# A gated block on one core: FFN operands as two fp16 halves with scales found on the chip, in place of fp32r halves, and seven of eight tiles transposed by DMA

## The chip, the core and the metric

One Trainium2 chip, one of its cores. The time is in device microseconds for one execution of the whole block; the time of a kernel is the median of its runs. A traced execution is shown as a profile: its engines are PE (TensorE; PEld is its weight loads), DVE (VectorE), ACT (ScalarE), POOL (GpSimd) and the DMA queues, most of which SP (SyncE) feeds.

## The reference

Two layers on x of shape (2, 512, 1024), in fp32. The first quantises the normalised x and a context to 8 bits and multiplies them; the second is an FFN with a base weight and eight gated low-rank experts.

```python
def _L0_xattn_ref(x1, x2, ...):
    q1 = fake_quant(x1, x1_scale, x1_zp)      # round, clip to 0..255
    q2 = fake_quant(x2, x2_scale, x2_zp)
    return jnp.matmul(q1, q2)

def _L0_ffn_ref(x, W_base, b_base, W_gate, W_thr, b_thr, A_w, B_w):
    base = jnp.einsum('bsd,od->bso', x, W_base) + b_base
    gate = jax.nn.softmax(xf @ W_gate.T, axis=-1)
    thr = jax.nn.sigmoid(xf @ W_thr + b_thr[0]) * MAX_THRESHOLD
    w = relu(gate - thr), divided by its sum
    h = jnp.einsum('nd,erd->ner', xf, A_w)
    moe = jnp.einsum('ner,ne,eor->no', h, w, B_w) * SCALING
    return base + moe
x = x + jnp.tanh(g_xattn[0]) * _L0_xattn_ref(_layernorm(x), ctx_4096, ...)
x = x + jnp.tanh(g_ffn[0]) * _L0_ffn_ref(_layernorm(x), ...)
```
(cut; the two lines on w are put in words)

## The kernel before

The 1024 rows of x are eight tiles of 128 rows; tiles 0 to 3 are batch 0, tiles 4 to 7 batch 1. There is no scheduler: each engine has its own program, written out in order by hand, and the programs meet at semaphores. An instruction that waits holds back everything behind it on its engine.

The first layer of a batch: ScalarE scales rows (`affine_q1`) and context chunks (`affine_ctx`) to 8 bits, VectorE centres them (`round_q1`, `round_ctx`), TensorE multiplies in bf16 (`product_step`, L931), VectorE adds the product to x (`add_product`, L721), and column sums for the zero points are scaled by ScalarE and added on GpSimd (`add_columns`). Batch 0 is done this way first; batch 1 stands in TensorE's order after tile 2 (`A1_AFTER = 3`: `first_half`, `second_half`), and its context is rounded between the steps of tiles 1 and 2 on VectorE.

The FFN keeps fp32 accuracy by splitting each operand into a high and a low part in fp32r: `split_hi` on ScalarE casts a transposed block from PSUM (L512), `split_lo` on VectorE subtracts (L735). All weights A, gates, W (eight row blocks) and B are turned on TensorE in half blocks of 512 columns, called flips (`flip_weights`, L1015). `early` lists A, the gates and the first two W blocks, `late` the rest; each flip has a PSUM bank, and a flip waits until the split of the one before it in that bank is read. Then per tile `combined` adds three products, high by high, high by low, low by high, for each of 8 row blocks, in three pieces of the 1162 columns (A, gates and W together):

```python
mm(o, hi, WTh[:, k, a:b], start=(k == 0), stop=False, skip_group_check=True)   # L1055
mm(o, hi, WTl[:, k, a:b], start=False, stop=False, skip_group_check=True)      # L1056
ins = mm(o, lo, WTh[:, k, a:b], start=False, stop=(k == KT - 1), ...)          # L1057
```

In tile 0 the flips `late[3:10]` stand between the row blocks of piece 0 and those of B in piece 2. After piece 0 VectorE takes the gates' largest (`gate_max`, L745), ScalarE the exponentials, VectorE the weights (`gate_weights`, to L764); TensorE flips the weighted hidden part (`flip_hw`, L1070) inside piece 2, and `moe` (L1079 to L1081) adds the experts; `finish` (L776) adds all to x on VectorE, once GpSimd has added the bias (`add_bias`, L440); SP stores the tile.

A tile's operand comes from `normalise` (ScalarE, L521, two work buffers). Tiles 0 to 4 are flipped on TensorE (`flip_ln`, L1043, eight fp32 transposes) and split as the weights are. Tiles 5 to 7 go by DMA: ScalarE parts the fp32 words into 16-bit halves (`halve`, L530), SP issues a DMA transpose, ScalarE joins the halves (`join`, L539) and casts (`joined_hi`), VectorE subtracts (`joined_lo`, L739).

## Time and profile before

| | us |
|---|---|
| three runs | 183.48, 182.09, 184.61 |
| median | 183.48 |
| span of the profiled execution, first to last instruction | 181.5 |
| TensorE busy in it | 173.8 |
| VectorE busy | 115.4 |
| ScalarE busy | 91.0 |
| GpSimd busy | 71.7 |

The span is one execution's; the runs' time also holds what lies around it. Busy time of TensorE is made of pipelined matmuls, so the step from one start or end to the next tells more than a duration.

### The profile page before, as it was taken

The page shows a single profiled execution, that of the slowest core. Times are in us where ns is not written, and L with a number is a line of the kernel's source. Part 1 is how long each engine was busy: PE and PEld are TensorE (multiplying, and loading weights), DVE is VectorE, ACT ScalarE, POOL GpSimd, SP SyncE. Part 2 cuts the span into 40 slices and gives each one's busy share as a digit, 9 for nine tenths or more (in the row PEclk, how much of TensorE's full clock was granted, in tenths as well). Part 3 has the DMA queues.
Part 4 walks back from the last instruction along what each step waited for, and adds up shares of the span by engine and source line. Part 5 has one row for each costly group of instructions (what it writes and reads, how often), then busy time and mean ns, then how long its engine had stood idle before and what let it go on. Part 6 is the DMA issues. An engine that isn't in the chain of part 4 may idle for free.

```text
span 181.5 us, 2896 instructions
## 1 busy us (share of the span) xinstructions
PE 173.8 (96%) x1058; PEld 151.0 (83%) x1058; DVE 115.4 (64%) x281; ACT 91.0 (50%) x123; POOL 71.7 (40%) x89
## 2 busy tenths in 40 slices
PE   4889999989999999999999999999999999999993
PEld 4774445769899999999954479999999999999993
DVE  0888969989887987978798564492451351351313
ACT  2389832584888945288610108042890890820300
POOL 3442004951001296185899998036500500500220
PEclk9999999999999999999999999999999999999999
DMA  5999999999340332065032000005309107102003
GB/s 219 308 394 386 389 404 412 344 353 394 111 121 0 97 134 116 4 117 162 14 88 88 0 0 0 4 0 110 121 0 177 58 0 183 50 4 116 2 0 116
DMA packets 19934, 25.39 MB, mean 140 GB/s; under 512 B 11207, under 2 KB 12615, under 8 KB 19920
## 3 DMA queue, kind: packets, MB, share of 16 engines
q1 hardware_dynamic: 19906, 25.21, 41.5%
q8 instruction: 8, 0.13, 0.3%
q14 instruction: 6, 0.05, 0.1%
q10 hardware_dynamic: 14, 0.00, 0.0%
HBM read 18.39 MB, written 4.19 MB: 124 GB/s over the span
## 4 chain that ended last, share of the span: by engine, by line
PE 89%; DVE 4%; DMA 3%; ACT 2%; ACTq 1%; issue 1%
PE bank L1055 19%; PE bank L1057 19%; PE bank L1056 19%; PE bank L931 14%; PE bank L1015 3%; DMA rt<-in_L_ffn_b_thr_dram 3%; PE bank L1043 2%; PE bank L1079 2%; PE bank L1081 2%; PE bank L1080 2%; PE bank L917 2%; PE bank L1086 1%; PE bank L991 1%; ACT WTh L512 1%; DVE q1T L655 1%; DVE q L689 1%
## 5 line engine op out<-in xcount | busy, mean ns | idle before, releaser
L1055 PE MATMUL bank<-WTh,lnTh 128*128 128x388 f32 (+3 forms) x192 | 67.2, 350 | 0.3 <-DVE lnTl L735 0.3
L1057 PE MATMUL bank<-WTh,lnTl 128*128 128x388 f32 (+3 forms) x192 | 65.1, 339 | 0.0
L1056 PE MATMUL bank<-WTl,lnTh 128*128 128x388 f32 (+3 forms) x192 | 65.0, 339 | 0.0
L1055 PEld LDWEIGHTS bank<-WTh,lnTh 128*128 128x128 f32 x192 | 36.1, 188 | 1.2 <-DVE lnTl L735 0.5
L1056 PEld LDWEIGHTS bank<-WTl,lnTh 128*128 128x128 f32 x192 | 36.2, 189 | 0.3
L1057 PEld LDWEIGHTS bank<-WTh,lnTl 128*128 128x128 f32 x192 | 36.2, 188 | 0.3
L440 POOL TENSOR_TENSOR xs<-xs,tb 128x1024 f32<-128x1024 f32 x8 | 19.3, 2408 | 39.5 <-ACT xs L494 39.5
L931 PE MATMUL bank<-q,q1T 128*128 128x512 bf16 x128 | 31.0, 389 | 0.0
L931 PEld LDWEIGHTS bank<-q,q1T 128*128 128x128 bf16 x128 | 12.6, 101 | 14.9 <-issue 1.7
L667 DVE BATCH_NORM_STATS2 st<-xs 128x6 f32<-128x512 f32 x32 | 20.9, 682 | 5.6 <-DMA xs<-in_x_dram 4.7
L434 POOL TENSOR_TENSOR xs<-xs,colbc 128x512 f32<-128x512 f32 x14 | 18.1, 1319 | 11.6 <-DVE xs L721 10.3
L776 DVE SCALAR_TENSOR_TENSOR xs<-bank,con,xs 128x250 f32<-128x250 f32 (+5 forms) x24 | 12.7, 566 | 8.9 <-PE bank L1081 5.2
L423 POOL TENSOR_TENSOR colacc<-colacc,q 128x512 f16<-128x512 f16 x12 | 15.0, 1246 | 4.1 <-DVE q L702 2.9
L552 ACT ACTIVATE gt<-bank,con 128x1 f32<-128x1 f32 x8 | 2.1, 261 | 26.0 <-DVE gt L745 26.0
L407 POOL TENSOR_TENSOR cf<-cf,mhalf 128x1 f32<-128x1 f32 x8 | 4.4, 550 | 26.4 <-DVE cf L680 26.3
L521 ACT ACTIVATE work<-xs,cf 128x1024 f32<-128x1024 f32 x8 | 10.0, 1248 | 8.5 <-POOL cf L408 8.5
L702 DVE TENSOR_SCALAR q<-q2u 128x1024 bf16<-128x1024 uint8 x16 | 13.6, 871 | 0.1
L721 DVE SCALAR_TENSOR_TENSOR xs<-bank,con,xs 128x512 f32<-128x512 f32 x16 | 11.3, 743 | 3.5 <-PE bank L931 3.4
L479 ACT ACTIVATE q1u<-xs,cf 128x1024 uint8<-128x1024 f32 x8 | 9.8, 1239 | 6.7 <-DVE q L692 3.8
L512 ACT CAST WTh<-bank 128x512 fp32r<-128x512 f32 (+1 forms) x19 | 10.1, 573 | 5.4 <-PE bank L1015 5.4
L735 DVE TENSOR_TENSOR hwTl<-bank,hwTh 128x128 fp32r<-128x128 f32 x8 | 2.3, 292 | 16.5 <-ACT hwTh L512 16.5
L735 DVE TENSOR_TENSOR WTl<-bank,WTh 128x512 fp32r<-128x512 f32 (+1 forms) x19 | 11.6, 657 | 0.8 <-ACT WTh L512 0.8
(102 smaller groups left out, 234.0 us busy)
## 6 DMA issues: line engine op xcount, KB each, us to landing
xs<-in_x_dram SPq DMA_DIRECT2D x8, 512.0 KB, 7.2
landing<-in_ctx_dram SPq DMA_DIRECT2D x8, 512.0 KB, 10.9
ring<-in_ctx_dram SPq DMA_DIRECT2D x8, 512.0 KB, 6.4
out_dram<-xs SPq DMA_DIRECT2D x7, 512.0 KB, 3.0
ring<-in_L_ffn_W_base_dram SPq DMA_DIRECT2D x4, 512.0 KB, 12.3
landing<-in_L_ffn_W_base_dram SPq DMA_DIRECT2D x4, 512.0 KB, 14.8
ring<-in_L_ffn_A_w_dram SPq DMA_DIRECT2D x1, 512.0 KB, 11.4
ring<-in_L_ffn_B_w_dram SPq DMA_DIRECT2D x1, 512.0 KB, 6.0
```

The costliest lines, as they stand in the source:

```text
L423: nc.gpsimd.tensor_tensor(colacc[:, h, :], colacc[:, h, :], tile, ALU.add).then_inc(col_added, 1)
L434: nc.gpsimd.tensor_tensor(part, part, colbc[:, h * H:(h + 1) * H], ALU.add).then_inc(cols_added, 1)
L440: nc.gpsimd.tensor_tensor(xs[:, t, :], xs[:, t, :], tb[:, :], ALU.add).then_inc(xb_ready, 1)
L512: nc.scalar.copy(hi, src).then_inc(flip_hi, 1)
L667: nc.vector.bn_stats(st[:, t, h, :], xs[:, t, h * H:(h + 1) * H]).then_inc(dve_step, 1)
L702: nc.vector.tensor_scalar(q, q2u[:, c % NU, :].rearrange("p (k n) -> p k n", k=2), -CENTRE, None, ALU.add).then_inc(q2_ready, 1)
L735: nc.vector.tensor_tensor(lo, src, hi.bitcast(F32), ALU.subtract).then_inc(flip_read, 1)
L776: nc.vector.scalar_tensor_tensor(out=part, in0=bank[3 * j + i][:, a:a + n], scalar=TGF, in1=part, op0=ALU.mult, op1=ALU.add).then_inc(out_ ...
L931: return mm(bank[prod_bank(h, m)][:, :], q1T[:, k, m * P:(m + 1) * P], q2[:, k, h * H:(h + 1) * H], start=(k == 0), stop=(k == KT - 1))
L1055: mm(o, hi, WTh[:, k, a:b], start=(k == 0), stop=False, skip_group_check=True)
L1056: mm(o, hi, WTl[:, k, a:b], start=False, stop=False, skip_group_check=True)
L1057: ins = mm(o, lo, WTh[:, k, a:b], start=False, stop=(k == KT - 1), skip_group_check=True)
```

## The change

A, gates and W, and the normalised rows, are held as two fp16 parts each instead of two fp32r parts; B and hw stay fp32r. Each of five operand groups (A, the gates, W 0 and 1, W 2 to 4, W 5 to 7) is multiplied by a scale that is found on the chip: the largest magnitude of each block is taken as it lies (`bound`: seven blocks on ScalarE, three on VectorE), gathered per group (`bound_group`), turned on TensorE (`flip_bounds`), reduced and cut to a power of two (`cut_bounds`), spread over the partitions by a small matmul (`spread_bounds`) and inverted (`make_scales`). There are three such rounds. `split_hi` and `split_lo` of these blocks then multiply by the scale and wait for it; `unscaling` on GpSimd prepares the inverse factors, which B, the gates and `finish` take up. Tiles 1 to 7 are no longer flipped on TensorE or halved: `normalise` runs twice, once in fp32 and once in fp16 (`nat` hi), VectorE subtracts (`natural_lo`), and one DMA transpose turns both parts. The pieces are 394, 384 and 384 columns (the last tile 394, 512, 256) instead of 388, 388, 386 (452, 452, 258). All loads go through one ring of 14 slots; ten small constants move from VectorE to GpSimd.

```diff
-    step = -(-WC // (2 * NP)) * 2
-    LAST = 258
+    OFF = 160 - GP
+    group_tiles = [(0, 1), (2, 3, 4), (5, 6, 7)]
+    edges = [0, 256, 640, O]
+    LAST = 256
...
-    by_dma = [t for t in range(T) if t > MT]
+    act_bounds = [("A", 0), ("W", 1), ("W", 2), ("W", 3), ("W", 4), ("W", 6), ("W", 7)]
+    dve_bounds = [("W", 0), ("gates", 0), ("W", 5)]
...
-        WTh = sb("WTh", [P, KT, WC], F32R)
+        WTh = sb("WTh", [P, KT, OFF + WC], FP16)
+        WTl = sb("WTl", [P, KT, OFF + WC], FP16)
+        nat = sb("nat", [P, 2, 2, D], FP16)
+        lnT = sb("lnT", [P, 2, 2, D], FP16)
...
             def transpose_ln(t):
+                sp.wait_ge(nat_lo, t)
+                if t >= 2:
+                    sp.wait_ge(base_part, NP * (t - 1))
+                sp.dma_start(lnT[:, t % 2, :, :].rearrange("p h (k t) -> p (h k) t", k=KT),
+                             nat[:, t % 2, :, :].rearrange("p h d -> p (h d)"), transpose=True
+                             ).then_inc(ln_transposed[t], 16)
...
+            transpose_ln(1)
             for t in range(T):
...
+                    if t == 0:
+                        transpose_ln(2)
...
+                    if 1 <= t and t + 2 < T:
+                        transpose_ln(t + 2)
...
-            for m in range(MT):
+            for m in range(MT - 1):
                 ln_coefs(0, m)
+            mark_rows()
+            constants()
+            ln_coefs(0, MT - 1)
             add_columns(0)
             ln_coefs(1, 1)
+            unscaling()
...
+            def bound(key):
+                n = act_bounds.index(key)
+                arrived(act, key)
+                if n >= 4:
+                    act.wait_ge(act_bounded, n - 3)
+                c = bound_column[key]
+                nc.scalar.activation(nat[:, n // 2 % 2, n % 2, :].bitcast(BF16), home(key), ACT.Abs,
+                                     accum_out=mx[:, c:c + 1]).then_inc(act_bounded, 1)
...
             def split_hi(key):
...
+                if key[0] in ("A", "gates", "W"):
+                    act.wait_ge(scale_ready, chain_of(key) + 1)
+                    g = scaled_by(key)
+                    nc.scalar.activation(hi, src, ACT.Copy, scale=scale_of[:, g:g + 1]).then_inc(flip_hi, 1)
...
             def normalise(t):
...
+                if t:
+                    if t >= 3:
+                        act.wait_ge(ln_transposed[t - 2], 16)
+                    else:
+                        act.wait_ge(act_bounded, len(act_bounds))
+                    nc.scalar.activation(nat[:, t % 2, 0, :], xs[:, t, :], ACT.Identity, bias=cf[:, 1, t, 4:5],
+                                         scale=cf[:, 1, t, 3:4]).then_inc(nat_hi, 1)
...
             scale_columns(0, 0)
+            bound(("A", 0))
+            bound(("W", 1))
+            bound(("W", 2))
+            bound(("W", 3))
             scale_columns(0, 1)
-            for key in early:
+            for key in early[:4]:
+                split_hi(key)
+            bound(("W", 4))
+            for key in early[4:]:
                 split_hi(key)
             normalise(0)
-            for key in [("ln", 0, 0), ("ln", 0, 1)] + late[:7]:
+            bound(("W", 6))
+            for key in [("ln", 0, 0), ("ln", 0, 1)] + late[:3]:
+                split_hi(key)
+            bound(("W", 7))
+            for key in late[3:7]:
                 split_hi(key)
             normalise(1)
...
+            def natural_lo(t):
+                dve.wait_ge(ln_ready, t + 1)
+                dve.wait_ge(nat_hi, t)
+                nc.vector.tensor_tensor(nat[:, t % 2, 1, :], work[:, t % NW, :], nat[:, t % 2, 0, :],
+                                        ALU.subtract).then_inc(nat_lo, 1)
...
             round_ctx(6)
+            bound(("W", 0))
+            bound(("gates", 0))
             row_term(0)
             round_ctx(7)
...
+            add_product(0, 0, 0)
+            bound_group(0)
+            add_product(0, 0, 1)
+            cut_bounds(0)
+            add_product(0, 0, 2)
+            add_product(0, 0, 3)
             add_column(0, 0, 0)
+            make_scales(0)
...
             add_product(0, 1, 1)
-            for key in early[4:]:
+            bound_group(1)
+            for key in early[4:6]:
                 split_lo(key)
+            cut_bounds(1)
+            split_lo(early[6])
             add_product(0, 1, 2)
+            make_scales(1)
+            bound(("W", 5))
             split_lo(("ln", 0, 0))
             split_lo(("ln", 0, 1))
...
             ln_moments(1, 1)
-            for key in late[3:10]:
+            bound_group(2)
+            split_lo(late[3])
+            cut_bounds(2)
+            split_lo(late[4])
+            make_scales(2)
+            for key in late[5:7]:
+                split_lo(key)
+            natural_lo(1)
+            for key in late[7:10]:
                 split_lo(key)
             for t in range(T):
+                if t + 1 == MT:
+                    natural_lo(MT)
                 gate_max(t)
...
                 finish(t)
+                if t + 2 < T and t + 2 != MT:
+                    natural_lo(t + 2)
...
-                    if k2 == 2 and 0 in after_tile:
-                        after_tile[0]()
+                    if b == 0 and k2 == 1:
+                        flip_bounds(0)
+                    if b == 0 and k2 == 2:
+                        spread_bounds(0)
...
-                            2: lambda: flip_early(4, 7)})
+                            2: lambda: (flip_early(4, 7), flip_bounds(1)),
+                            3: lambda: spread_bounds(1)})
...
-                if t in by_dma:
-                    pe.wait_ge(ln_lo, by_dma.index(t) + 1)
+                if t:
+                    pe.wait_ge(ln_transposed[t], 16)
+                    combined(t, 0)
                 else:
                     pe.wait_ge(flip_read, read_no["ln", t, 1] + 1)
-                combined(t, 0, late[3:10] if t == 0 else ())
+                    combined(t, 0, late[3:10], {2: lambda: flip_bounds(2), 3: lambda: spread_bounds(2)})
...
-                if t + 1 < T and t + 1 not in by_dma:
-                    flip_ln(t + 1)
```

The three steps of one round of bounds, cut:

```python
def bound_group(p):        # VectorE: waits for the group's blocks on both engines
    nc.vector.tensor_reduce(mx[:, 2 + p:3 + p], mx[:, first:first + n_blocks], AX.X, ALU.max).then_inc(bounds_ready, 1)
def flip_bounds(p):        # TensorE
    pe.wait_ge(bounds_ready, p + 1)
    for i, c in enumerate((0, 1, 2) if p == 0 else (2 + p,)):
        ins = nc.tensor.transpose(pb[0:1, i * P:(i + 1) * P], mx[:, c:c + 1], idf[:, :])
def cut_bounds(p):         # VectorE, on one partition
    dve.wait_ge(flipped, flip_no["bounds", p] + 1)
    link(nc.vector.tensor_reduce(top[0:1, 0, 0:n], src, AX.X, ALU.max))
    nc.vector.tensor_scalar(top[0:1, 1, 0:n], ..., EXPONENT_BITS, None, ALU.bitwise_and).then_inc(bounds_cut, 1)
def spread_bounds(p):      # TensorE
    pe.wait_ge(bounds_cut, p + 1)
    mm(bank[...][:, 3 * P:3 * P + n], ones_row[:, :], top[0:1, 1, 0:n], ...).then_inc(bounds_spread, 1)
def make_scales(p):        # VectorE
    dve.wait_ge(bounds_spread, p + 1)
    nc.vector.tensor_scalar(inv_scale[...], src, 1.0 / OPERAND_TOP, ..., ALU.mult, ALU.max).then_inc(bounds_read, 1)
    nc.vector.reciprocal(scale_of[...], inv_scale[...]).then_inc(scale_ready, 1)
```

## Rows read from the trace of the kernel before

**Rows 1.** page, whole span: busy time (share) and instructions; granted clock by slice
```profile
PE 173.8 (96%) x1058; PEld 151.0 (83%) x1058; DVE 115.4 (64%) x281; ACT 91.0 (50%) x123; POOL 71.7 (40%) x89
...
PEclk9999999999999999999999999999999999999999
```
**Rows 2.** windows: stretch, its length, busy PE, PEld, DVE, ACT, POOL, clock, DMA
```profile
31.00:41.00 10.00, 9.48 (x70) 6.93 (x69) 9.08 (x19) 6.78 (x13) 7.48 (x7) 1.00 0.99 354
...
136.00:150.00 14.00, 14.00 (x82) 13.96 (x81) 4.58 (x14) 8.24 (x9) 2.42 (x1) 1.00 0.35 76
```
**Rows 3.** timeline of PE, tile 1: start, duration, engine, line, operation
```profile
61.67 0.34 PE L1055 MATMUL bank<-WTh,lnTh 128*128 128x388 f32 x1
...
65.92 1.04 PE L1043 MATMUL bank<-idf,work 128*128 128x128 f32 x8
66.71 0.42 PE L1055 MATMUL bank<-WTh,lnTh 128*128 128x388 f32 x1
...
76.84 0.34 PE L1055 MATMUL bank<-WTh,lnTh 128*128 128x388 f32 x1
```
**Rows 4.** chain of work that ended last, 16-bit matmuls: start, duration
```profile
93.92 0.21 PE bank L999
94.13 8.63 PE bank L931 x40
```
**Rows 5.** groups by shape, ACT: busy and mean ns, idle before
```profile
L521 ACT ACTIVATE work<-xs,cf 128x1024 f32<-128x1024 f32 x8 | 10.0, 1248 | 8.5 <-POOL cf L408 8.5
L512 ACT CAST WTh<-bank 128x512 fp32r<-128x512 f32 x18 | 10.0, 593 | 5.4 <-PE bank L1015 5.4
...
L501 ACT ACTIVATE colbc<-bank,con 128x512 f32<-128x512 f32 x4 | 2.7, 687 | 18.3 <-PE bank L999 12.2 <-PE bank L991 6.1
```
**Rows 6.** groups by shape, DVE
```profile
L735 DVE TENSOR_TENSOR WTl<-bank,WTh 128x512 fp32r<-128x512 f32 x18 | 11.5, 681 | 0.8 <-ACT WTh L512 0.8
...
L739 DVE TENSOR_TENSOR lnTl<-ring,lnTh 128x1024 fp32r<-128x1024 f32 x3 | 3.7, 1225 | 2.0 <-ACT lnTh L545 2.0
```
**Rows 7.** timeline of DVE: first product, gates of tile 0, moments, tile 1
```profile
26.88 2.72 DVE L721 SCALAR_TENSOR_TENSOR xs<-bank,con,xs 128x512 f32<-128x512 f32 x4
...
49.92 0.15 DVE L745 TENSOR_REDUCE gt<-bank 128x1 f32<-128x8 f32 x1
...
61.64 1.28 DVE L667 BATCH_NORM_STATS2 st<-xs 128x6 f32<-128x512 f32 x2
...
63.32 1.28 DVE L667 BATCH_NORM_STATS2 st<-xs 128x6 f32<-128x512 f32 x2
...
67.15 1.53 DVE L776 SCALAR_TENSOR_TENSOR xs<-bank,con,xs 128x250 f32<-128x250 f32 x3 [0.38 <-POOL xs L440]
68.61 0.15 DVE L745 TENSOR_REDUCE gt<-bank 128x1 f32<-128x8 f32 x1
...
70.58 0.35 DVE L764 SCALAR_TENSOR_TENSOR hw<-bank,gt 128x128 f32<-128x128 f32 x1
```
**Rows 8.** timeline of ACT around 30 us
```profile
30.24 0.69 ACT L501 ACTIVATE colbc<-bank,con 128x512 f32<-128x512 f32 x1 [5.56 <-PE bank L991]
```
**Rows 9.** timeline of PE, first matmul of combined(0,1)
```profile
50.38 0.42 PE L1055 MATMUL bank<-WTh,lnTh 128*128 128x388 f32 x1
```
**Rows 10.** timeline of POOL before finish(2)
```profile
87.00 2.80 POOL L423 TENSOR_TENSOR colacc<-colacc,q 128x512 f16<-128x512 f16 x2 [2.94 <-DVE q L702]
89.76 2.39 POOL L440 TENSOR_TENSOR xs<-xs,tb 128x1024 f32<-128x1024 f32 x1
```
**Rows 11.** DMA issues, transposes of halves: count, median us to landing
```profile
ring<-ring SPq DMA_TRANSPOSE x3, 4.3
```
**Rows 12.** timeline of PEld, first product matmuls
```profile
14.05 0.15 PEld L931 LDWEIGHTS bank<-q,q1T 128*128 128x128 bf16 x1 [0.28 <-DVE q1T L655]
14.48 0.15 PEld L931 LDWEIGHTS bank<-q,q1T 128*128 128x128 bf16 x1 [0.28 <-issue]
```
**Rows 13.** waits: us in total, times, longest
```profile
PEld bank L1043 <- ACT work L521: 0.7, 1, 0.7
```

More of the change, by code:

```diff
@@ L88, in gated_block @@
         if t == 0:
-            flips += late[3:12]
-        if t + 1 < T and t + 1 not in by_dma:
-            flips += [("ln", t + 1, 0), ("ln", t + 1, 1)]
+            flips += late[3:5] + [("bounds", 2)] + late[5:12]
         flips += [("hw", t, 0)]
@@ L116, in gated_block @@
     col_sums = [k for k in flips if k[0] == "cols"]
-    reads = [k for k in flips if k[0] not in ("q1", "rows", "cols")]
+    reads = [k for k in flips if k[0] not in ("q1", "rows", "cols", "bounds")]
     split_keys = reads
@@ L324, in _ @@
             load_x(MT + 3)
-            for n in range(NS + 1, len(chunks)):
+            for n in range(CPB + 3 + O // P, len(chunks)):
                 load(n)
+            transpose_ln(1)
             for t in range(T):
@@ new lines, in bound @@
+            def bound(key):
+                c = bound_column[key]
+                if key[0] == "gates":
+                    dve.wait_ge(gflat_loaded, 2 * 16)
+                    src = gflat[:, :]
+                else:
+                    arrived(dve, key)
+                    src = home(key)
+                nc.vector.tensor_reduce(mx[:, c:c + 1], src, AX.X, ALU.max,
+                                        apply_absolute_value=True).then_inc(dve_bounded, 1)
+            def bound_group(p):
+                own = [k for k in dve_bounds if chain_of(k) == p]
+                others = [k for k in act_bounds if chain_of(k) == p]
+                dve.wait_ge(dve_bounded, dve_bounds.index(own[-1]) + 1 if own else 1)
+                dve.wait_ge(act_bounded, act_bounds.index(others[-1]) + 1)
+                first = bound_column["W", group_tiles[p][0]]
+                nc.vector.tensor_reduce(mx[:, 2 + p:3 + p], mx[:, first:first + len(group_tiles[p])], AX.X,
+                                        ALU.max).then_inc(bounds_ready, 1)
@@ L772, in finish @@
                 dve.wait_ge(xb_ready, t + 1)
-                for i, (a, c, n) in enumerate(outputs_of(t)):
+                if t == 0:
+                    dve.wait_ge(unscale_ready, 3)
+                for i in range(NP):
                     dve.wait_ge(base_part, NP * t + i + 1)
-                    part = xs[:, t, c:c + n]
-                    nc.vector.scalar_tensor_tensor(out=part, in0=bank[3 * j + i][:, a:a + n], scalar=TGF, in1=part,
-                                                   op0=ALU.mult, op1=ALU.add).then_inc(out_part, 1)
+                    for p, a, c, n in segments_of(t, i):
+                        part = xs[:, t, c:c + n]
+                        ins = nc.vector.scalar_tensor_tensor(out=part, in0=bank[3 * j + i][:, a:a + n],
+                                                             scalar=out_scale[:, p:p + 1], in1=part,
+                                                             op0=ALU.mult, op1=ALU.add)
+                    ins.then_inc(out_part, 1)
             ln_moments(0, 0)
@@ L846, in _ @@
                         split_lo(key)
-                if t + 1 < T and t + 1 not in by_dma:
-                    split_lo(("ln", t + 1, 0))
-                    split_lo(("ln", t + 1, 1))
                 if t + 1 == A1_AFTER:
@@ L908, in flip_bank @@
                     pe.wait_ge(row_terms, 1)
+                elif old and old[0] == "bounds":
+                    pe.wait_ge(bounds_read, old[1] + 1)
                 elif old:
@@ L1149, in _ @@
                         flip_weight(key)
-                if t + 1 < T and t + 1 not in by_dma:
-                    flip_ln(t + 1)
                 if t == 0:
```

289 lines of the change are left out of this document (164 added, 125 removed).

## The prediction

> **What bounds the kernel now.** I read the page first [rows 1]: TensorE is busy 96% of the span, VectorE 64%. Then the stretches [rows 2], since the share is a mean over stages: from 31 to 41 us, where the FFN's weights are prepared, TensorE has 9.48 of 10 us and VectorE 9.08; from 136 us on TensorE is full and VectorE has 4.58 of 14. So a microsecond that TensorE saves is worth its full length late; in the first half VectorE is a second bound a little under the first, and what is put into its strict order there can come out as a wait of TensorE.
>
> **TensorE's gain.** One tile of the FFN is 72 matmuls in `combined`, 9 in `moe`, one `flip_hw`, and for tiles 1 to 4 a `flip_ln` of 8 transposes. Tile 1 starts at 61.67, tile 2 at 76.84: 15.17 us [rows 3]. The first 24 matmuls end at 65.92: 0.177 us for one of 388 columns. The flip lasts until 66.71 and makes the next matmul 0.08 longer: 0.87. Three pieces are 72 x 0.177 = 12.77, so `moe` and the hw flip are 15.17 - 12.77 - 0.87 = 1.53.
> In 16 bits, 512 columns take 8.63/40 = 0.2157 us, and the one fp16 matmul shown 0.21 [rows 4]: 0.4213 ns a column against 0.457 in fp32r. The new pieces of 394, 384 and 384 columns then cost 1162 x 0.4213 = 0.4895 us for each of 24 passes, 11.75 a tile: 1.02 saved, 8.2 in 8 tiles (the last tile's other split has as many columns). Bounds: fp16 no faster than fp32r, nothing; 2.4 GHz to the column, 0.484, 9.2. I take the 16-bit rows. Four flips go: 3.5. Added transposes and spreads of bounds (8 small ones) are about 1.2 us, all in waits counted below. **Gain 11.7 us.** `moe` stays fp32r: nothing.
>
> **What must be hidden.** New or larger work, each priced by its nearest row:
> - ScalarE `bound`, seven times 1024 columns with an accumulator: between a 1024-wide copy (two of the 593 ns casts less overlap, about 1.1) and 1248 ns plus a read of the sum; 1.25 taken [rows 5]. Scaled casts: 687 ns instead of 593.
> - VectorE `bound`, three: 1.15 to 1.23 for 1024 fp32 elements, as L739's; less only if a reduction reads two at a time, 0.7. I take 1.15. `cut_bounds` over 384 elements of PSUM: between 0.15 (8 elements) and 0.68 (512 elements); 0.55 with a link and a mask is 0.75, the two narrow ones 0.45. `make_scales` 0.35 (a scaling and a reciprocal, linked), `bound_group` 0.16, as the reduction of 8 elements [rows 6, 7]. The split's subtract becomes the three-operand form, four of which take 2.72 us in a row, 0.68 each as the first 681 ns of the plain one; overlap makes that 0 to 0.06 more each, and I take 0.03.
> - `natural_lo`: 1.2 as L739, once a tile; it takes the place of two subtracts of 681 ns, but at another point of the order. `gate_max` gets one more linked step, 0.2.
> - `nat` hi: a second 1.15 us pass of ScalarE after `normalise`, in place of the two ln casts; `halve`, `join` and `joined_hi` go, in a stretch where ScalarE is not the bound: nothing.
> - Ten constants go from VectorE (1.5 us) to GpSimd, ahead of `ln_coefs(0,3)`: `affine_q1(3)` comes 0.4 us later, `round_q1(3)` 0.9 earlier, and `flip_q1(3)` 0.4 earlier. VectorE's `bound` of W0 and the gates fills the wait for the row sums there: nothing. ScalarE's bounds of A, W1, W2 and W3 lie in its 5.56 us wait for the column sums [rows 8] and take 5.0: nothing, but if weights land over 0.5 us later it shows.
>
> **The head, followed.** I lay the new order of all four engines beside the old times, with the durations above. VectorE goes from the first `add_product` to `gate_max(0)` in 49.92 - 26.88 = 23.0 us [rows 7]. It now begins at 26.3 and gets: `bound(W5)` 1.15, three `bound_group` 0.5, three cuts 1.65, three scales 1.05, the longer subtracts 0.5 (17 of them), `natural_lo(1)` 1.2, and three waits: 0.55 for `flip_bounds(0)`, which is put behind a chunk of the product; 0.45 for the cast of W5's first half, which needs the third scale; 1.65 for `nat` hi of tile 1, since `natural_lo(1)` stands ahead of the splits of late[7] to [9] and ScalarE comes to that pass only after seven casts and two bounds. That is 8.7; about 1.6 of old waits for casts vanish. `gate_max(0)` at 26.3 + 23.0 + 7.1 = 56.4.
> TensorE on that path: `combined(0,0)` starts at 43.35, since the ln splits stand behind `bound(W5)` and `make_scales(1)`. At k = 2 it stops in `flip_bounds(2)` for 1.95 us (until `bound_group(2)`, behind `ln_moments(1,1)`), after piece 0 for 2.05 more, as late[10] wants the bank of late[7]. `combined(0,1)` starts at 56.25 (50.38 before [rows 9]), takes 3.9, waits 0.3 for late[11], 4.8 for piece 2 with the B flips, 1.4 for `moe`: tile 1 at 66.8, against 61.67. That is 5.1 later although tile 0 itself saved 1.0 and a flip of 0.9: **the head loses 7.0 us.**
>
> **After the head.** VectorE leaves tile 0's splits at 65.3 with four `ln_moments` (63.32 - 61.64 = 1.68 each), `finish(0)` (1.45) and now `natural_lo(2)` (1.2) ahead of `gate_max(1)`: 74.9 (68.61 before, `finish` from 67.15), and hw is ready 2.5 later (2.3 before, to 70.93, and a step) [rows 7], at 77.4. TensorE, shorter by 1, wants it at 66.8 + 8.85 = 75.65: 1.75 lost. The second tile is 13.3 without a wait. `finish(2)` hangs on `add_bias(2)`, and that on GpSimd's `sum_k(11)` behind `round_ctx(11)`, now at 91.6: 2.8 and 2.4 more [rows 10], so its first part is written at 97.4; `first_half` wants that bank at 96.8: 0.6 lost. In tiles 3 and 4 `natural_lo` stands ahead of `gate_max` too, once behind `normalise(4)` and its second pass, once behind `finish(3)`; old slack at those points was about 1.4, less 1.4 of new work and 0.7 of TensorE's gain: 0.7 and 0.85 lost. The transposes by DMA (4.3 us of the old ones, as many bytes [rows 11]) are issued behind `finish(t)` and its store on SP's queue, and land some 2 us or more before their tile: nothing; if one were 2 us later it would show in tile 5 first. Tiles 5 to 7 gain in full. **After the head 3.9 us are lost.**
>
> Sum: 181.5 - 11.7 + 7.0 + 3.9 = 180.7 us of span, 0.8 less. The median of the runs is 183.48, 2.0 above this span, for what lies around it: 182.7. The gain is sound to about 1 us; the head's waits are products of an order on four engines and are sound to 3 or so.
>
> **Rivals.**
> *The bounds are hidden after all* (0.2). If VectorE's new steps are cheaper or ScalarE comes earlier, the two stops of TensorE, 1.95 and 2.05 us, vanish and the rest stays: 182.7 - 4 = 178.7. For it: VectorE still has 0.9 us in 10 free from 31 us on [rows 2]. Against it: its free time was waiting for casts that now carry more. With the wait for hw(1) gone too it is 177.
> *TensorE's clock falls in the head* (0.15), and the change ends slower than before. It starts at its lower level: the weights of bf16 matmuls of 512 columns go in 0.43 us apart at 14.05 [rows 12], so 1.2 GHz, against 0.2157 later, though the page gives the granted clock as full in every slice [rows 1]; ahead of it TensorE had only small transposes and waits. Between 35 and 56 us TensorE now stands still in pieces of up to 2 us, some 7 in all; before, its longest wait there was 0.7 [rows 13] and the level held. If those let it fall by 53 us, `combined(0,1)`, 3.9 us that stand on the path, takes twice as long: 182.7 + 3.9 = 186.6, and 191 if it takes until the end of tile 0. It decides from the first stop that is long enough. The Trainium skill (TensorE: Matmul & The Clock Gate, Part 1) says that the throttled clock is the default and that only sustained activity releases it; by that rule this rival is the likelier the more the head's stops add up, and the trace agrees in that the kernel starts slow.
> *fp16 goes at fp32r's pace* (0.05): no 8.2 us, 191. The fp16 row [rows 4] speaks against it, but there are two of them only.
>
> **How the numbers follow.** Forecast as worked out 0.6, with 180 to 186 of its own; hidden 0.2; clock 0.15; fp16 no faster 0.05. The range leaves out the far end of both sides: 178.5 to 188. A measurement of this kernel tells about 2% from no change, 179.8 to 187.2: faster 0.2 (most of the first rival, a little of the forecast), slower 0.18 (half of the second, the third, the forecast's upper end), same 0.62.
>
> **What would show it.** `combined` matmuls 0.162 to 0.166 us apart in tiles 5 to 7 and a tile of 13.3; tile 1 starting near 66.8; TensorE waiting at `flip_bounds(2)` and at late[10]; VectorE ahead of `natural_lo(1)` idle for ScalarE; `flip_hw(1)` waiting for VectorE. Wrong if tile 1 starts before 63 (the head hides the bounds), or if `combined(0,1)` takes over 5 us (clock).

## The result and the profile after

The changed kernel took 188.38 us (median of four runs, 187.12 to 189.11) against 183.28 in four runs of the kernel before beside it: a ratio of 1.027 (95% interval 1.020 to 1.034). The forecast was 182.7 with a range to 188.0. The profiled execution took 188.16 us and has a span of 186.2, 2.2 below the median. Medians, here and below, are of executions in the core's usual state; one of e5's four (190.71 us) fell into a slower one and is left out.

The page of the changed kernel, busy times and granted clock by slice, and three stretches of it (length, busy PE, PEld, DVE, ACT, POOL, clock, DMA):

```profile
PE 166.3 (89%) x1031; PEld 103.1 (55%) x1037; DVE 123.8 (67%) x295; ACT 89.8 (48%) x127; POOL 78.0 (42%) x111
...
PEclk9999999999879999999999999999999999999999
...
31.00:41.00 10.00, 8.77 (x56) 5.53 (x55) 9.79 (x23) 7.74 (x13) 7.38 (x7) 1.00 1.05 381
50.00:62.00 12.00, 10.60 (x62) 7.17 (x61) 7.88 (x19) 8.92 (x15) 1.44 (x7) 0.87 0.38 55
136.00:150.00 14.00, 12.92 (x80) 7.97 (x79) 6.15 (x23) 5.99 (x11) 2.67 (x2) 1.00 0.58 141
```

TensorE has 7.5 us less to do than in [rows 1] and yet ends 4.7 later: it waits. In the first stretch VectorE is now the full engine (9.79 of 10) and TensorE has 8.77, where [rows 2] has 9.08 and 9.48; in the last TensorE has a gap where it had none.

What TensorE waits for, in the whole span (sum, times, longest):

```profile
PE bank L1247 <- DVE hw L910: 5.4, 4, 1.9
PE bank L1263 <- POOL WTl L433: 2.7, 1, 2.7
PE bank L1191 <- DVE WTl L826: 2.2, 3, 1.2
PE bank L1168 <- DVE mx L852: 2.0, 2, 1.8
```

The first line is `flip_hw` in tiles 1 to 4; the kernel before has no wait there at all. The 2.7 us stand at the start of both kernels (2.6 before). No wait of TensorE in this list ends on a DMA transpose of the new kind (`lnT`): these landed ahead of their tiles.

TensorE's timeline, taken apart (start, duration, idle before):

```profile
43.67 0.33 PE L1232 MATMUL bank<-WTh,lnT 128*128 128x394 f16 x1 [0.64 <-DVE lnT L829]
48.05 0.27 PE L1168 MATMUL bank<-idf,mx 128*1 128x128 f32 x1 [1.85 <-DVE mx L852]
...
51.07 0.54 PE L1232 MATMUL bank<-WTh,lnT 128*128 128x394 f16 x1
51.40 0.54 PE L1233 MATMUL bank<-WTl,lnT 128*128 128x394 f16 x1
...
56.31 1.31 PE L1191 MATMUL bank<-idf,ring 128*128 128x128 f32 x8 [1.22 <-DVE WTl L826]
57.46 0.33 PE L1232 MATMUL bank<-WTh,lnT 128*128 128x384 f16 x1
...
68.21 0.34 PE L1232 MATMUL bank<-WTh,lnT 128*128 128x394 f16 x1
...
79.12 0.33 PE L1247 MATMUL bank<-idf,hw 128*128 128x128 f32 x1 [1.86 <-DVE hw L910]
...
83.64 0.34 PE L1232 MATMUL bank<-WTh,lnT 128*128 128x394 f16 x1
...
93.92 0.33 PE L1247 MATMUL bank<-idf,hw 128*128 128x128 f32 x1 [1.24 <-DVE hw L910]
...
98.67 0.38 PE L1091 MATMUL bank<-q,q1T 128*128 128x512 bf16 x1
...
156.50 0.34 PE L1232 MATMUL bank<-WTh,lnT 128*128 128x394 f16 x1
156.68 0.33 PE L1233 MATMUL bank<-WTl,lnT 128*128 128x394 f16 x1
156.85 0.33 PE L1234 MATMUL bank<-WTh,lnT 128*128 128x394 f16 x1
...
169.85 0.34 PE L1232 MATMUL bank<-WTh,lnT 128*128 128x394 f16 x1
```

Tile 1 starts at 68.21 where [rows 3] has 61.67, `combined(0,1)` at 57.46 where [rows 9] has 50.38. The two stops of the head are there (1.85 and 1.22). At 51 us matmuls lie 0.33 us apart, twice the 0.167 of the last rows: the clock's lower level. The tile that starts at 156.50 takes 13.35.

VectorE in the same execution: what stands ahead of the gates of tiles 1 and 2, and two operations that took longer than they do alone. Behind them GpSimd's bias add and its sum:

```profile
73.72 1.53 DVE L925 SCALAR_TENSOR_TENSOR xs<-bank,out_scale,xs 128x256 f32<-128x256 f32 x3 [0.33 <-POOL xs L516]
75.17 1.22 DVE L882 TENSOR_TENSOR nat<-work,nat 128x1024 f16<-128x1024 f32 x1
76.30 0.16 DVE L888 TENSOR_REDUCE gt<-bank 128x1 f32<-128x8 f32 x1
...
80.00 2.73 DVE L788 TENSOR_SCALAR q<-q2u 128x1024 bf16<-128x1024 uint8 x3
...
88.06 1.21 DVE L882 TENSOR_TENSOR nat<-work,nat 128x1024 f16<-128x1024 f32 x1
...
91.82 1.01 DVE L901 SCALAR_TENSOR_TENSOR gt<-gt 128x8 f32<-128x8 f32 x1
...
78.62 2.36 POOL L516 TENSOR_TENSOR xs<-xs,tb 128x1024 f32<-128x1024 f32 x1 [2.01 <-ACT xs L576]
...
87.02 5.79 POOL L499 TENSOR_TENSOR colacc<-colacc,q 128x512 f16<-128x512 f16 x4
```

`gate_max(1)` comes at 76.30 (68.61 in [rows 7]), behind four `ln_moments`, `finish(0)` and `natural_lo(2)`; the row at 88.06 is `natural_lo(3)`, ahead of `gate_max(2)`. The eight-column step of L901 takes 0.23 us in tiles 0, 1, 3 and 4; here it ends at 92.83, as GpSimd's sums do (87.02 and 5.79: 92.81).

### The profile page after: what moved, and what is told of

The parts are those of the page before. It is cut to its first block, busy times and chain, and to the rows that moved or that the text cites. A ratio compares the mean times of both kernels' runs of the same rounds, so it can differ in the third digit from the quotient of the medians.

```text
span 186.2 us, 2933 instructions
## 1 busy us (share of the span) xinstructions
PE 166.3 (89%) x1031; PEld 103.1 (55%) x1037; DVE 123.8 (67%) x295; ACT 89.8 (48%) x127; POOL 78.0 (42%) x111
## 4 chain that ended last, share of the span: by engine, by line
PE 37%; DVE 32%; issue 8%; ACT 7%; DMA 7%; POOL 6%; SPq 1%; DVEq 0%; ACTq 0%; POOLq 0%
PE bank L1232 8%; PE bank L1234 8%; PE bank L1233 8%; PE bank L1091 7%; DVE st L752 6%; DMA ring<-in_ctx_dram 5%; DVE WTl L826 5%; DVE nat L882 3%; DVE xs L810 3%; POOL xs L516 2%; DVE xs L925 2%; DVE q L778 2%; DMA q1T<-q 2%; POOL xs L510 1%; ACT work L615 1%
## 5 line engine op out<-in xcount | busy, mean ns | idle before, releaser
L1232 PE MATMUL bank<-WTh,lnT 128*128 128x384 f16 (+3 forms) x192 | 63.4, 330 | 0.8 <-DVE lnT L829 0.6
L1234 PE MATMUL bank<-WTh,lnT 128*128 128x384 f16 (+3 forms) x192 | 63.3, 329 | 0.0
L1233 PE MATMUL bank<-WTl,lnT 128*128 128x384 f16 (+3 forms) x192 | 63.1, 329 | 0.0
L1232 PEld LDWEIGHTS bank<-WTh,lnT 128*128 128x128 f16 x192 | 19.1, 99 | 14.4 <-issue 2.2
L1234 PEld LDWEIGHTS bank<-WTh,lnT 128*128 128x128 f16 x192 | 18.8, 98 | 12.8 <-issue 0.3
L1233 PEld LDWEIGHTS bank<-WTl,lnT 128*128 128x128 f16 x192 | 18.9, 99 | 11.2
L925 DVE SCALAR_TENSOR_TENSOR xs<-bank,out_scale,xs 128x384 f32<-128x384 f32 (+2 forms) x25 | 13.0, 554 | 13.0 <-PE bank L1258 9.3
L633 ACT ACTIVATE gt<-bank,con,b_scale 128x1 f32<-128x1 f32 x8 | 2.8, 351 | 35.5 <-DVE gt L891 35.5
L567 ACT ACTIVATE q2u<-ring,prm,con 128x1024 uint8<-128x1024 f32 x16 | 19.1, 1230 | 0.6 <-DVE q L788 0.5
L605 ACT ACTIVATE WTh<-bank,scale_of 128x512 f16<-128x512 f32 (+1 forms) x19 | 11.9, 667 | 6.2 <-PE bank L1191 6.1
L826 DVE SCALAR_TENSOR_TENSOR WTl<-bank,scale_of,WTh 128x512 f16<-128x512 f32 (+1 forms) x19 | 13.0, 718 | 1.4 <-ACT WTh L605 1.3
L1191 PE MATMUL bank<-idf,ring 128*128 128x128 f32 x72 | 11.5, 293 | 2.2 <-DVE WTl L826 2.2
## 6 DMA issues: line engine op xcount, KB each, us to landing
ring<-in_L_ffn_B_w_dram SPq DMA_DIRECT2D x1, 512.0 KB, 16.2
```

Of the source, the lines that this page charges most:

```text
L567: nc.scalar.activation(q2u[:, c % NU, :], s, ACT.Identity, bias=Z2, scale=R2).then_inc(ctx_affine, 1)
L826: nc.vector.scalar_tensor_tensor(out=lo, in0=src, scalar=scale_of[:, g:g + 1], in1=hi, op0=ALU.mult, op1=ALU.subtract).then_inc(flip_read, 1)
L925: ins = nc.vector.scalar_tensor_tensor(out=part, in0=bank[3 * j + i][:, a:a + n], scalar=out_scale[:, p:p + 1], in1=part, op0=ALU.mult, op ...
L1232: mm(o, hi, wh, start=(k == 0), stop=False, skip_group_check=True)
L1233: mm(o, hi, wl, start=False, stop=False, skip_group_check=True)
L1234: ins = mm(o, lo, wh, start=False, stop=(k == KT - 1), skip_group_check=True)
```

## The experiments

The theory: TensorE's gain is there, and the time is lost because VectorE (in places ScalarE and GpSimd) comes to the gates and to the third scale late, since other work stands ahead of them in a fixed order. The rivals: the search for scales and the new subtraction are simply too much work; TensorE's clock; the DMA transposes. The transposes need no run, as TensorE waits for none of them. There are twelve runs, each beside the kernel before.

| kernel | median us | ratio to before (95%) | tile 1, tile 2, product, tile 3, tile 7 start |
|---|---|---|---|
| before | 182.3 to 182.5 | 1 | 61.67, 76.84, 92.02, 106.08, 164.29 |
| changed | 188.38 | 1.027 (1.020 to 1.034) | 68.21, 83.64, 98.67, 113.74, 169.85 |
| e1 stops filled | 187.66 | 1.025 (1.019 to 1.032) | 68.22, 83.66, 98.69, 113.78, 169.88 |
| e2 fixed scales | 182.39 | 0.998 (0.995 to 1.001) | 62.94, 78.37, 93.41, 108.47, 164.61 |
| e3 head's order | 185.93 | 1.017 (1.012 to 1.023) | 63.87, 82.63, 96.20, 111.07, 167.21 |
| e4 gates first | 187.87 | 1.027 (1.022 to 1.033) | 68.38, 81.72, 100.98, 115.01, 169.48 |
| e5 both orders | 186.40 | 1.025 (1.022 to 1.028) | 64.27, 81.27, 94.62, 114.64, 168.07 |
| e6 gates mended | 187.62 | 1.028 (1.023 to 1.032) | 68.78, 82.12, 95.47, 115.85, 169.28 |
| e7 small low half | 182.94 | 1.004 (1.002 to 1.007) | 66.84, 81.22, 95.16, 110.46, 164.46 |
| e8 e5 with fixed scales | 184.12 | 1.010 (1.008 to 1.013) | 61.35, 78.88, 92.23, 112.52, 165.95 |
| e9 orders again | 178.39 | 0.976 (0.971 to 0.980) | 64.05, 77.40, 90.97, 105.72, 159.92 |
| e10 e2 and e7 | 177.73 | 0.972 (0.967 to 0.977) | 62.10, 76.44, 90.60, 105.69, 159.67 |
| e11 e9, all subtractions on VectorE | 178.43 | 0.976 (0.970 to 0.981) | 64.16, 77.84, 91.41, 105.94, 160.13 |
| e12 e11's order behind the head only | 182.60 | 1.000 (0.996 to 1.003) | 68.65, 82.00, 95.57, 110.09, 164.31 |

(e12 has e9's subtraction on GpSimd; e9 against e11, 178.39 and 178.43, shows no difference by it. The kernel before took 183.28 beside the changed kernel and up to 1 us less beside the experiments, so a difference to 188.38 is sound to about 1 us. The starts are of one profiled execution each.)

**e1: the stops filled.**

```diff
 def flip_bounds(p):
     pb = flip_bank(("bounds", p))
+    if p == 2:
+        fill(pb, 32)          # mm(pb[:, 0:P], idb, idb), 32 times
     pe.wait_ge(bounds_ready, p + 1)
...
+    pe.wait_ge(bounds_read, 3)
+    fill(bank[6], 20)
     for key in late[10:12]:
```

> The changed kernel with 32 idle 16-bit products of 128 columns put where TensorE waits for the third group's bound (1.85 us in the changed kernel), and 20 where it waits for the bank of W's tile 7 (1.22 us). They write a bank that is overwritten behind them; nothing else is changed. If the fall of the granted clock to 0.87 between 50 and 62 us is only what follows from the two stops, the granted clock stays at 1.0 there, combined(0,0) ends about 1.3 us earlier, tile 1 starts near 67 instead of 68.2 and the time is about 187.2. Rival: the clock is the whole of the loss behind 182.7, then about 183. Rival: the clock falls for another reason, then the matmuls still lie 0.33 us apart between 49.7 and 52.9 and the time stays at 188.4.

The same stretch of e1, to be held against the 0.87 above:

```profile
50.00:62.00 12.00, 10.72 (x85) 7.74 (x86) 8.47 (x22) 9.58 (x16) 1.45 (x7) 1.00 0.27 58
```

The clock held, and tile 1 starts at 68.22 all the same (67 expected). TensorE still waits 1.10 us for late[10], since VectorE gives the pace there. In this execution the head began 0.77 later (tile 0 at 44.44 instead of 43.67), so the clock may be worth those 0.8 us; the time moved by 0.7, less than the intervals. The runs of the changed kernel itself give more: 187.12 us where the mean granted clock was 0.999, 188.16 to 189.11 in the three where it was 0.991. So the fall follows on a wait, and is worth some 0.7 to 1.5 of the 5.1 us.

**e2: constant scales, no search.**

```diff
-            bound(("A", 0))
-            bound(("W", 1))
...
+    nc.gpsimd.memset(inv_scale[:, cols], 1.0 / scale)      # 131072, 8192, 131072
+    nc.gpsimd.memset(scale_of[:, cols], scale).then_inc(scale_ready, 1)
```

> The changed kernel without the search for scales: no bound is computed, flipped, cut or spread, and the scales are constants written by GpSimd (131072 for A and W, 8192 for the gates). So the whole of what the search costs is taken away, work and waits together. If the amount of that work is what the change loses, the head is as early as the forecast of fp16 alone would have it: tile 1 near 61, and with 8.2 us saved by the combined products and little waiting the time is near 175 to 177. If the loss is for the most part VectorE's order behind the head (waits of 1.9, 1.2, 1.2 and 1.1 us at the flip of hw in tiles 1 to 4), tile 1 starts near 62.5, those waits are still there, and the time is about 181 to 183.

The second of the two outcomes: 6.0 us less, 5.3 of it before tile 1; behind it the starts run in step with the changed kernel, 5.2 to 5.3 us earlier. The waits at `flip_hw` are what they were:

```profile
PE bank L1223 <- DVE hw L904: 5.4, 4, 1.9
```

So the search is not the whole: without it the kernel only equals the one before, and the gain of the fp16 matmuls is still missing.

**e3: the head in another order, same work.**

```diff
-    ln_moments(1, 1)                  # VectorE
     bound_group(2)
     split_lo(late[3])
     cut_bounds(2)
     split_lo(late[4])
     make_scales(2)
-    for key in late[5:7]: ...
-    natural_lo(1)
-    for key in late[7:10]: ...
+    split_lo(late[5])
+    ln_moments(1, 1)
+    for key in late[6:10]: ...        # natural_lo(1): behind late[10:12]
...
-    for key in late[3:7]: ...         # ScalarE
-    normalise(1)
-    for key in late[7:10]: ...
+    for key in late[3:12]: ...
+    gate_exps(0)
+    normalise(1)
```

> The changed kernel with the same work in another order in the head. VectorE takes the third group's bound before the moments of tile 1, ScalarE casts all of W and finds the exponentials before it normalises tile 1, natural_lo(1) comes behind the gates, GpSimd makes the unscaling factors before tile 1's coefficients. If order is what costs the head, TensorE waits under 0.3 us for the third group, the clock holds 1.0, combined(0,1) starts near 53.6 to 54.5 instead of 57.5 and tile 1 near 64.5 instead of 68.2; with half a microsecond to one lost again at the flips of hw the time is 184.5 to 185.5. If the amount of bounding work is what costs it, the same work ends when it did, the wait comes back as one for a split (late tiles 5 to 11), tile 1 starts at 67 or later and the time is 187 to 188.5.

Tile 1 starts 4.3 us earlier, a little better than expected, with every bound still computed: half of the head's loss is order. But tile 1 itself takes most of it back:

```profile
63.87 0.34 PE L1226 MATMUL bank<-WTh,lnT 128*128 128x394 f16 x1
...
76.46 0.33 PE L1241 MATMUL bank<-idf,hw 128*128 128x128 f32 x1 [3.54 <-DVE hw L905]
...
76.84 0.52 PE L1227 MATMUL bank<-WTl,lnT 128*128 128x384 f16 x1
77.16 0.52 PE L1228 MATMUL bank<-WTh,lnT 128*128 128x384 f16 x1
```

An earlier tile 1 waits longer for its gates, and behind that stop the clock falls: matmuls lie 0.32 us apart to 79.1 (granted clock 0.59 from 76 to 80). Tile 1 takes 18.76 us instead of 15.43, half of it by the longer wait (3.54 instead of 1.86), half by the clock. 2.4 us were left in the time, which is 0.4 above the range expected.

**e4, e5, e6: the gates first, three tries that missed.** e4 moves the moments of later tiles, `finish(1)` and `natural_lo(3)`, `(4)` behind the gates (the edits from here on are cut to the lines that matter):

```diff
-    if t + 1 == MT: natural_lo(MT)
     gate_max(t)
     gate_weights(t)
+    if t + 1 == MT: natural_lo(MT)
+    if t == 1: ln_moments(1, 3)
+    if t == 2:
+        round_q1(MT + 2)
+        round_q1(MT + 3)
```

> The changed kernel with the head untouched and, from tile 1 on, the gates ahead of what can wait: moments of later tiles, finish(1) and natural_lo(3) and (4) come behind the gates on VectorE, ScalarE takes three context chunks later, GpSimd adds the bias of tiles 0 and 3 before it makes later coefficients. If the waits of 1.9, 1.2, 1.2 and 1.1 us at the flips of hw of tiles 1 to 4 and what surrounds the batch-1 product are a matter of order, tile 1 starts at 68.2 as before, each flip of hw in tiles 1 to 4 waits under 0.4 us, the last tile starts 4 to 5 us earlier (165 to 166 instead of 169.85) and the time is 183.5 to 184.5. If VectorE has too much to do there, or the shared waits for GpSimd decide, the waits move to the product (q1's transposes, column sums) or to the first column adds, and the time is 186.5 to 188.5.

Tile 1 is as it should be, 13.34 us. Then VectorE rounded two q1 tiles and a context chunk (91.50 to 95.9) ahead of the low half of hw(2), which TensorE wants before `moe(2)`:

```profile
96.16 0.54 PE L1260 MATMUL bank<-BTh,hwTh 128*128 128x256 f32 x1 [2.73 <-DVE hwTl L832]
```

The wait had moved by one instruction. e5 mends this and takes e3's head:

```diff
+    if t + 1 == A1_AFTER: round_q1(MT + 2)
     split_lo(("hw", t, 0))
...
+    round_q1(MT + 3)
+    finish(1)
+    round_ctx(CPB + 3)
```

> The changed kernel with all of its work, in another order in the head (as in e3) and behind it. Behind it, unlike e4, hw's low half comes ahead of the rounding of q1(7), ScalarE finds the exponentials of tile 2 before the affine of q1(7), and the moments, coefficients and normalising of tile 3 come behind the rounding for the batch-1 product. If the loss is order, tile 1 starts near 63.9 (as in e3), tiles 1 and 2 take 13.3 to 13.8 us each as in e4's tile 1 (68.38 to 81.72), the product starts at 90.6 to 91.5, the last tile at 158 to 160 and the time is 177.5 to 180, below before. If VectorE's amount of work decides in tiles 1 and 2, its work ends no sooner, the wait comes back at a flip of hw, at the low half of hw or at the transposes of q1, the product starts near 95 and the time is 182 to 185.

Neither outcome: the product starts at 94.62, as the second had it, but the time is 186.4, above both. Two rows of TensorE, and ScalarE ahead of the first:

```profile
75.63 0.33 PE L1245 MATMUL bank<-idf,hw 128*128 128x128 f32 x1 [2.31 <-DVE hw L908]
...
109.65 0.59 PE L1159 MATMUL bank<-colacc,ones_h 128*128 128x512 f16 x1 [4.28 <-POOL colacc L498]
...
67.67 3.49 ACT L569 ACTIVATE q2u<-ring,prm,con 128x1024 uint8<-128x1024 f32 x3
71.07 2.36 ACT L561 ACTIVATE q1u<-xs,cf 128x1024 uint8<-128x1024 f32 x2
73.33 0.33 ACT L635 ACTIVATE gt<-bank,con,b_scale 128x1 f32<-128x1 f32 x1
```

VectorE had the largest gate at 70.26, as planned; ScalarE first finished five passes for batch 1 and gave the exponentials 3 us later. The second wait is GpSimd's: tile 3's coefficients, placed between its column sums, held them until 99.97. e6, the order of e5 with the old head, shows the same 4.28 at the same place, tiles 1 and 2 at 13.34 and 13.35, and so no gain in the time. In all three the clock fell behind these stops too (granted 0.72 from 94 to 100 us in e4, 0.76 from 109 to 116 in e5 and e6). By their times alone e4 and e6 fall into the ranges that their expectations gave to the rival, VectorE's amount of work; the rows name single misplaced operations on three engines, and e9 puts that to the test.

> The changed kernel with its own head and the order behind the head of e5. If order causes the waits behind the head, tile 1 starts at 68.2 to 68.4, tile 2 at 81.7, the product at 95 to 96 (101.0 in e4, where the low half of hw(2) came late by 2.73 us), the last tile at 163 to 164.5 and the time is 182.5 to 184. If amount decides, the waits come back in another place once more and the time is 186 to 188.

**e7: the subtraction for the low half, 16 of 1024 columns.**

```diff
-    nc.vector.tensor_tensor(nat[:, t % 2, 1, :], work[:, t % NW, :], nat[:, t % 2, 0, :],
+    nc.vector.tensor_tensor(nat[:, t % 2, 1, 0:16], work[:, t % NW, 0:16], nat[:, t % 2, 0, 0:16],
```

> The changed kernel with one thing left out: of the subtraction that makes the low halves of the normalised tiles 1 to 7 only 16 of 1024 columns are computed (the rest of the low half is whatever lay there), so 7 times 1.22 us on VectorE become 7 times some 0.1 us, and every order and wait stays. If what stands ahead of the gates on VectorE sets the flips of hw, each of the waits in tiles 1 to 4 shrinks by about 1.1 us (1.9, 1.2, 1.2, 1.1 become 0.8, 0.1, 0.1, 0), the wait for W's tile 7 in the head too, and the time is 183 to 184.5. If another engine holds the gates (GpSimd's bias adds, ScalarE's normalising), VectorE only waits longer at them and the time stays at 187 to 188.5.

As the first theory had it, and a little more, 5.4 us. The four waits of 5.4 us became three of 1.3:

```profile
PE bank L1247 <- DVE hw L910: 1.3, 3, 0.8
```

The gain comes in steps (tile 1 starts 1.4 us earlier, tile 2 2.4, the product 3.5, tile 7 5.4). The operation is 1.22 us on an engine that is busy 67% of the span, and those ahead of a gate cost about their length. e7 takes away work and place together; that the place counts and not the load is shown by e11 below, which keeps the work.

**e8 and e10: the same two taken away elsewhere.** e8 is e5 with constant scales, e10 is e2 with e7's edit.

> The order of e5 with the search for scales left out and constant scales as in e2. If the search costs time by where it stands, e5 hides it for the most part and this kernel is at most 2 us faster than e5. If its cost is its amount of work (2.5 us on VectorE and 8 us on ScalarE in a head that both fill), the gain is the 6.0 us that leaving it out gave the changed kernel (188.4 to 182.4), all at tile 1's start, which then is near 58 to 59 instead of 63.9.

Between the two: 2.3 us, tile 1 2.9 earlier and not 5 to 6. The better head hides over half of the search. (e8 loses 0.5 of the 2.9 in tile 1, where its clock fell, to 0.62 from 72 to 76 us, and e5's did not.)

> The changed kernel with both left out: the search for scales (as in e2: constants of 131072 and 8192) and the subtraction for the low halves of the normalised tiles 1 to 7 but for 16 of 1024 columns (as in e7; the low halves are zeroed once by GpSimd). e2 took 6.0 us off (188.4 to 182.4) and e7 5.4 (188.4 to 182.9). If these two are the price of the change and apart from each other, the time is 177.0 (188.4 less 11.4), the 11.7 us that the forecast gave to the fp16 passes and the missing flips show in full but for some 5 us that casts and the leftover waits keep. If both hide the same wait, the time is 180 to 182.5.

177.73 against 177.0: the two prices are nearly apart from each other.

**e9, e11, e12: a third order.** ScalarE finds tile 1's exponentials after two context chunks and adds the row term at once; GpSimd sums without a stop for tile 3; TensorE takes the second column sum a tile later; the rest as in e5. In e9 GpSimd also makes `natural_lo(2)`; e11 puts that back.

```diff
     gate_exps(t)                      # ScalarE
+    if t + 1 == MT: normalise(MT)
+    if t + 1 == A1_AFTER: affine_q1(MT + 3)
     add_row_term(t)
+    if t + 2 == A1_AFTER: affine_ctx(CPB + 2)
     split_hi(("hw", t, 0))
+    if t + 2 == A1_AFTER:
+        affine_q1(MT)
+        affine_q1(MT + 1)
...
-    second_half(1, {1: lambda: column_sums(1)})      # TensorE
+    second_half(1, {2: lambda: column_sums(1)})
```

> The changed kernel with the head of e3 and a third order behind it, with all of its work. In e5 the flip of hw(1) waited 2.31 us because ScalarE took three context chunks and two affines (5.9 us) ahead of the exponentials of tile 1, and the product waited 4.28 us for GpSimd's sums, which stood behind tile 3's moments. Here ScalarE finds the exponentials of tile 1 after two chunks and adds the row term at once, GpSimd makes natural_lo(2) instead of VectorE and no longer waits for tile 3 between its sums, and TensorE takes the second column sum one tile later. If the waits of e5 were order, tile 1 starts near 64.3, tile 2 near 77.7, the product near 91 to 91.5, tile 3 near 105.5 to 107, the last tile near 159 to 161 and the time is 177.5 to 180, below before. If VectorE's and GpSimd's work fill tiles 1 and 2 whatever the order, waits of 3 us or more stay there, tile 3 starts at 109 or later and the time is 181.5 to 184.

> e9 with one operation put back: natural_lo(2) on VectorE behind finish(0) and ahead of the gates of tile 1, as in the changed kernel, so that order alone differs from the changed kernel. If order is what counts, the flip of hw(1), which stood without a wait in e9 at 72.94, waits 0.3 to 0.9 us, and the time is 178.6 to 179.5. If it is VectorE's amount of work in tile 1, the 1.2 us come back whole at the flip and in what follows, with waits at the product, and the time is 179.8 to 181.

> The order of e9 behind the head with the changed kernel's own head. If the two parts are apart from each other, tile 1 starts at 68.2 to 68.8, tiles 1 and 2 take 13.35 us each, tile 3 starts near 110 and the last tile near 164, and the time is 182.6 to 183.2: 4.2 to 4.8 us above e9, and the order behind the head is worth 5 to 6 us. If the head's gain of e3 (2.4 us in the time, where tile 1 started 4.3 us earlier) was all that the head is worth, the time is 180.8 to 181.2.

178.39, 178.43 and 182.60; e11 is a little below its range, as the flip of hw(1) does not wait. e11 does every operation of the changed kernel on the same engine, and is 10.0 us faster than it and 2.4% faster than the kernel before (interval 1.9 to 3.0%): it beats both. Nothing is left at `flip_hw` (TensorE's waits, then VectorE, ScalarE and TensorE around tile 1):

```profile
PE bank L1269 <- POOL WTl L432: 2.7, 1, 2.7
PE bank L1083 <- DVE q L780: 2.0, 2, 1.0
PE bank L1197 <- DVE WTl L831: 1.2, 3, 0.8
...
69.02 1.22 DVE L888 TENSOR_TENSOR nat<-work,nat 128x1024 f16<-128x1024 f32 x1
70.15 0.16 DVE L894 TENSOR_REDUCE gt<-bank 128x1 f32<-128x8 f32 x1
...
70.65 0.35 ACT L641 ACTIVATE gt<-bank,con,b_scale 128x1 f32<-128x1 f32 x1 [0.73 <-DVE gt L897]
...
72.56 0.35 DVE L916 SCALAR_TENSOR_TENSOR hw<-bank,gt 128x128 f32<-128x128 f32 x1
72.83 1.27 DVE L757 BATCH_NORM_STATS2 st<-xs 128x6 f32<-128x512 f32 x2
...
74.71 1.89 DVE L793 TENSOR_SCALAR q<-q2u 128x1024 bf16<-128x1024 uint8 x3
...
73.05 0.27 PE L1253 MATMUL bank<-idf,hw 128*128 128x128 f32 x1
```

hw is written by 72.9 and flipped at 73.05. e12 is 4.2 us above e11, which is what the head's order is worth once the gates no longer take it back (the clock included: e12's falls in the head, e11's not); the order behind the head is worth 5.8 (188.38 to 182.60).

## Why the prediction was wrong, point by point

**TensorE's gain: right.** `combined` matmuls lie 0.167 us apart for 394 columns and 0.1625 for 384, and a tile without a wait takes 13.35 (13.3 forecast), 0.95 less than before and not 1.02. That fp16 goes at fp32r's pace is refuted.

**The prices: right, for an operation that runs alone.** VectorE's `bound` 1.20 us, the cut 0.27 and 0.14 where it is one value wide, ScalarE's `bound` 1.05 and a read of 0.2, the scaled cast 0.69, `natural_lo` 1.22. The DMA transposes landed in 4.4 us, ahead of their tiles.

**The head: right mechanisms, 1.4 us too small.** Tile 0 began at 43.67 (43.35), the stop at the third bound was 1.85 (1.95), the one at late[10] 1.22 (2.05), VectorE idled for ScalarE ahead of `natural_lo(1)` (1.58). `combined(0,1)` came at 57.46 (56.25) and tile 1 at 68.21 (66.8). The clock's fall lies on the way there, so the second rival began to happen; it fell earlier than that rival had it, in `combined(0,0)`, and was back at 53.2 before the piece that would have cost 3.9. e1 and the runs of the changed kernel price it at 0.7 to 1.5. In e12, which has the same head, the fall lies where the rival had it: ten matmuls of `combined(0,1)`, from 56.73 to 59.61, are 0.32 us apart. So that the head's sum came within 1.4 us is in part luck: the stop at late[10] was 0.8 shorter, and the clock, not in the sum, took that back. (Two sums of the forecast lack a little: 56.25 and the four terms behind it give 66.65, not 66.8, and 65.3 and what follows it 74.7, not 74.9.)

The rule of the Trainium skill that the forecast named there (TensorE: Matmul & The Clock Gate, Part 1: the throttled clock is the default, and sustained activity releases it) agrees with these rows: the lower level came behind a stop and ended under matmuls without a gap.

**After the head: this is the step that failed.** Forecast: 3.9 us lost. With 9.8 us to gain from tile 1's start (seven tiles of 1.02 and three flips of 0.87) and 1.93 gained (117.08 from there to the last matmul before, 115.15 after), it is 7.8. By tile it was: 1.75 forecast for tile 1, and 1.86 at the flip, 2.1 in all; "the second tile is 13.3 without a wait", and it took 15.03, 1.24 of it at its flip, 1.7 lost; 0.6 at the product, and 1.0, for q1's transpose (0.87) and not for the bias; 0.7 and 0.85 for tiles 3 and 4, and 1.4 and 1.3. The rest, some 0.3, goes with the smaller gain of 0.95 a tile. The largest miss is tile 2, at which the forecast put nothing: it counted `natural_lo` ahead of the gates of tiles 1, 3 and 4, and names no `natural_lo(3)` ahead of `gate_max(2)` (the row at 88.06). With that operation small, in e7, tile 2 takes 13.94. What else the forecast had wrong is that it took slack at the gates from old times and let each operation keep its alone time: in tile 2 the three `round_ctx` took 2.73 instead of 1.89 beside GpSimd, then L901 0.8 more, and `natural_lo(4)`, ahead of `gate_max(3)`, took 2.19 instead of 1.22 beside GpSimd's column adds.

The sum is then 181.5 - 11.7 + 8.4 + 7.8 = 186.0 of a span of 186.2. Of the missed 5.7 us, 1.4 are the head, 3.9 the gates and the product, 0.2 what this sum leaves and 0.2 that the profiled execution lies below the median.

What the prediction had no rival for is that the same operations in another order give 178.4. Of the 16.2 us lost in the head and behind it, order alone gives back 9.8 (span 186.2 to 176.4 in e11): 4.0 of the 8.4 in the head, 5.7 of the 7.8 behind it. e11's span is still 6.6 above 181.5 - 11.7; by e8 some 2.9 of that are the search, and the rest was not taken apart.

## What to carry to other kernels

When one engine gains, follow first the engine that feeds its next synchronous step: put that step (here the gates) ahead of everything that can wait, on each of the engines that it passes, or much of the gain comes back as a wait. Price an operation by where it stands: seven subtractions of 1.22 us on an engine with a third of its time free cost 5.4 us in one order; in e11's order all seven are still there, on the same engine, and no flip of hw waits. An order mended at one place shows its next bound (e3, e4 and e5 each found one); the chain of who waits for whom has to be followed through to the end of the stage before a time is expected.
